# An MoE and BitNet feed-forward kernel: U's products, the copy of x and the first expert's weight cuts put elsewhere

**Profiler page.** The page is one execution under the profiler, slowest core; times in us unless marked ns, Lnnn a source line. Parts: engine busy times, 40 slices in busy tenths (PEclk is TensorE's granted clock), DMA queues, the critical chain, the costliest instruction groups (busy, mean ns, idle before and its releaser), DMA issues.

```text
span 411.7 us, 10642 instructions
## 1 busy us (share of the span) xinstructions
PE 319.7 (78%) x3149; PEld 246.5 (60%) x3150; DVE 279.1 (68%) x647; ACT 232.2 (56%) x495; POOL 127.1 (31%) x170
## 2 busy tenths in 40 slices
PE   4898090799999999899999999809987851865573
PEld 4365040688988988799888999804544320533452
DVE  2539972447875687567776555652666999779977
ACT  3365020349753676466655555543886998696272
POOL 7130001335554655555556555310000000551100
PEclk9995555699999999999999999965999996889598
DMA  6970576445433255322222233233000000021206
GB/s 204 409 250 13 168 266 230 143 131 140 107 88 67 40 153 143 53 52 43 50 48 43 40 53 53 24 82 138 0 2 0 0 2 0 1 77 53 76 0 205
DMA packets 29224, 37.52 MB, mean 91 GB/s; under 512 B 8022, under 2 KB 24598, under 8 KB 28950
## 3 DMA queue, kind: packets, MB, share of 16 engines
q1 hardware_dynamic: 21782, 26.55, 19.0%
q0 software_dynamic: 7424, 10.75, 13.5%
HBM read 24.25 MB, written 10.95 MB: 85 GB/s over the span
## 4 chain that ended last, share of the span: by engine, by line
PE 54%; DVE 20%; issue 12%; ACT 5%; DMA 4%; SPq 2%; POOLq 1%; POOL 1%; DVEq 1%; ACTq 0%; PEldq 0%
PE ps L1548 19%; PE ps L1530 17%; DVE peak L1310 4%; DVE early L1329 3%; PE ps L1582 2%; PE ps L1615 2%; PE ps L1412 2%; DVE early L1300 2%; DVE wdec L1300 2%; PE ps L1503 1%; DMA x_rows<-early,row_of_result 1%; DVE x_sb L1337 1%; PE ps L1573 1%; DMA early<-h_rows,row_now 1%; PE ps L1492 1%
## 5 line engine op out<-in xcount | busy, mean ns | idle before, releaser
L814 ACT ACTIVATE early<-ps,b_now 128x128 f32<-128x128 f32 x256 | 79.9, 363 | 72.7 <-PE ps L1530 68.6
L1530 PE MATMUL ps<-early,w_area 128*128 128x128 f16 x1536 | 93.5, 222 | 5.2 <-issue 3.9
L1530 PEld LDWEIGHTS ps<-early,w_area 128*128 128x128 f16 x1536 | 89.4, 99 | 9.5 <-issue 7.4
L1548 PE MATMUL ps<-w_area,early 128*128 128x256 f16 x768 | 91.8, 276 | 1.3 <-DVE early L1213 0.7
L1548 PEld LDWEIGHTS ps<-w_area,early 128*128 128x128 f16 x768 | 72.2, 99 | 14.6 <-DVE early L1213 2.5
L660 POOL DMA_INDIRECT x_rows<-early,row_of_result x32 | 51.9, 1623 | 56.7 <-DVE early L1222 35.9
L1213 DVE TENSOR_TENSOR early<-early 128x256 f16<-128x256 f32 x128 | 54.5, 426 | 4.4
L1211 DVE CAST early<-early 128x256 f16<-128x256 f32 x128 | 39.1, 305 | 20.7 <-ACT early L814 20.5
L1615 PE MATMUL ps<-h_tok,w1qT 128*128 128x512 f16 x128 | 31.9, 400 | 19.9 <-DVE early L1302 13.7
L1222 DVE SCALAR_TENSOR_TENSOR early<-ps,weight_now,peak 128x256 f32<-128x256 f32 x32 | 15.5, 484 | 39.5 <-PE ps L1548 39.5
L643 POOL DMA_INDIRECT early<-h_rows,row_now x32 | 32.6, 1017 | 25.1 <-POOL row_now L640 25.1
(11 more groups left out here) (235 smaller groups left out, 466.9 us busy)
## 6 DMA issues: line engine op xcount, KB each, us to landing
w_area<-in_L_ffn_W_dram SPq DMA_DIRECT2D x8, 1024.0 KB, 5.3
wdec<-in_L_cond_W_dec_dram SPq DMA_DIRECT2D x1, 3855.0 KB, 17.2
x_sb<-in_x_dram SPq DMA_DIRECT2D x4, 512.0 KB, 4.9
h_rows<-h_cut SPq DMA_DIRECT2D x4, 512.0 KB, 4.0
x_rows<-x_sb SPq DMA_DIRECT2D x1, 2048.0 KB, 9.9
wdec<-in_L_ffn_w_dram SPq DMA_DIRECT2D x2, 1024.0 KB, 7.0
x_sb<-x_rows SPq DMA_DIRECT2D x8, 256.0 KB, 4.7
h_cut<-early POOLq DMA_DIRECT2D x8, 256.0 KB, 2.3
```

What stands on the lines that cost most here:

```text
L814: ins = act.activation(g32[v][:, f * P:(f + 1) * P], hidden(f), ACT.Gelu, bias=b1_now[:, u, f:f + 1], scale=1.0 / W_SCALE)
L1530: ins = pe.matmul(dst, w[u][:, c * F + f * P:c * F + (f + 1) * P], xgT[v][:, (part_x * DC + c) * P:(part_x * DC + c + 1) * P], start=(m == ...
L1548: ins = pe.matmul(ps[:, 4 + v, 0:D], g[v][:, f * P:(f + 1) * P], w[u][:, WN + f * D:WN + (f + 1) * D], start=(f == 0 and m == 0), stop=(f ...
```

**Old kernel.**

- median of 3 runs: 411.37 us
- profiled execution: 413.54 us
- its span: 411.7 us
- PE / DVE / ACT / POOL busy: 319.7 / 279.1 / 232.2 / 127.1 us
- mean granted TensorE clock: 0.888 of full speed
- a high cut of a quarter of an expert's weights (L745, ACT): 1051 ns, x16 in all
- a low cut of a quarter (L1144, DVE): 1220 ns, x16 in all
- DMA of W_dec / x2's copy / each bit weight: 17.2 / 9.9 / 7.0 us from issue to landing

**Reference program.**

```python
# x: 2 x 1024 x 256 float32; E = 8 experts, F = 1024, top 2, capacity C = 1024 rows per expert; K = 30
h = relu(x @ w_down[b]) @ w_up[b] + x              # weights scaled by the condition
logits = h @ Wg; gates = softmax(logits)           # first and second choice per token
pos1, pos2 = places in the experts' queues         # cumulative sums over the 2048 tokens
xe[idx, pos] += h[token]                           # rows of each expert
ye = gelu(xe @ W1[e] + b1[e]) @ W2[e] + b2[e]
x2 = x + (w1 * ye[idx1, pos1] + w2 * ye[idx2, pos2])
U = (cond @ W_dec + b_dec).reshape(B, 257, K)      # W_dec: 128 x 7710
y = x2 @ (U[:, :-1] @ V) + U[:, -1] @ V
out = x2 + bit_linear(silu(depthwise_conv(bit_linear(y, w1))), w2)
```

**Modification.** U's products go from behind the table's products to ahead of them, behind the up projection. The increments of `rows_turned` stand right behind the table. The order of the sync engine's transfers changes: x2's copy ahead of the stores of h; U's store ahead of the bit weights; U's load behind the second expert's first load. The first expert's high cuts (ACT) and low cuts (DVE) are put among the relus and gate copies. GpSimd sums U's bias after the last result. The logits of block 1 go ahead of the down projection of block 3.

```diff
@@ sync engine
-            load_w1(0, 0)
+            sp.dma_start(raw[0][:, 0:WN].rearrange("p (c f) -> p c f", c=DC),
+                         W1[0].rearrange("(c p) f -> p c f", p=P)).then_inc(first_w1_in, 16)
...
+            for n in range(1, NBLK):
+                sp.wait_ge(tokens_in[n], 16)
+            sp.dma_start(x2_by_tile, x_sb[:, :, :]).then_inc(x_rows_out, 16)
...
             save_h(NBLK - 1)
-            sp.wait_ge(tokens_in[1], 16)
-            sp.wait_ge(tokens_in[2], 16)
-            sp.wait_ge(tokens_in[3], 16)
-            sp.dma_start(x2_by_tile, x_sb[:, :, :]).then_inc(x_rows_out, 16)
-            sp.wait_ge(u_summed, 4)
-            sp.wait_ge(u_bias_summed, 1)
-            load_bitnet()
-
             sp.wait_ge(u_evacuated, 4)
             for b in range(B):
                 sp.dma_start(u_rows[b].rearrange("(k q r) -> q k r", q=4, r=UN),
                              u_evac[b:97 + b:32, :, :]).then_inc(u_out, 16)
-            sp.wait_ge(u_out, 16 * B)
-            for b in range(B):
-                sp.dma_start(uT[:, b, :, :], u_rows[b].rearrange("(c p k) -> p c k", c=DC, p=P)).then_inc(u_in, 16)
+            sp.wait_ge(u_bias_summed, 1)
+            load_bitnet()
 
             sp.wait_ge(rows_gathered[0], 16)
             sp.wait_ge(plan_done, 1)
             second = fields(sp, 0, NEXT, AFTER)
             with sp.If(second[NEXT_TILES - NEXT] > 0):
                 load_w1(second[0].with_bounds(min_val=0, max_val=E - 1), 1)
+            sp.wait_ge(u_out, 16 * B)
+            for b in range(B):
+                sp.dma_start(uT[:, b, :, :], u_rows[b].rearrange("(c p k) -> p c k", c=DC, p=P)).then_inc(u_in, 16)
@@ GpSimd
             gather(0, 0, 0)
 
-            pool.wait_ge(u_in, 16 * B)
-            pool.wait_ge(small_in, 16 * 5)
-            for b in range(B):
-                pool.tensor_tensor(u_sum[:, b, :, :], uT[:, b, :, :], bdecT[:, :, :], ALU.add).then_inc(u_biased, 1)
...
             pool.sem_inc(results_all_added, 1)
+            pool.wait_ge(u_in, 16 * B)
+            pool.wait_ge(small_in, 16 * 5)
+            for b in range(B):
+                pool.tensor_tensor(u_sum[:, b, :, :], uT[:, b, :, :], bdecT[:, :, :], ALU.add).then_inc(u_biased, 1)
@@ ScalarE
+            act.wait_ge(first_w1_in, 16)
+            act.sem_inc(expert_in[0], 16)
+            cut_hi(0, 0)
+            cut_hi(0, 1)
             relu(1)
             evac_x(3)
             act.wait_ge(gate_summed, 1)
             act.activation(gate_up[0:H, :, :].rearrange("p b e -> p (b e)"), ps[0:H, 6, 0:B * E], ACT.Copy).then_inc(gate_done, 1)
+            act.wait_ge(expert_in[0], 32)
+            cut_hi(0, 2)
             relu(2)
+            cut_hi(0, 3)
             relu(3)
 
-            act.wait_ge(expert_in[0], 32)
-            for step in range(Q):
-                cut_hi(0, step)
@@ VectorE
             evac_x(3)
...
+            def cut_first_lo(step):
+                dve.wait_ge(w_high_cut, step + 1)
+                cut_lo(0, step)
+
+            cut_first_lo(0)
             copy_x_gate(2)
+            cut_first_lo(1)
+            cut_first_lo(2)
             copy_x_gate(3)
+            cut_first_lo(3)
...
-            dve.wait_ge(w_high_cut, Q)
-            for step in range(Q // 2):
-                cut_lo(0, step)
-
...
             dve.wait_ge(u_out, 16 * B)
             evac_xg(0, 0)
-            for step in range(Q // 2, Q):
-                cut_lo(0, step)
@@ TensorE
             down(2)
             logits(0)
+            logits(1)
             down(3)
-            for n in range(1, NBLK):
-                logits(n)
+            logits(2)
+            logits(3)
...
             for j in range(4, PAIRS):
                 up(j)
 
+            pe.wait_ge(wdec_in, 16)
+            pe.wait_ge(cond_spread, B + 1)
+            pe.wait_ge(h_done, 6)
+            for n in range(NU // 4):
+                for q in range(4):
+                    m = n * 4 + q
+                    ins = pe.matmul(ps[32 * q:32 * (q + 1), n, 0:UN], cond32[:, :], wdec[:, m * UN:(m + 1) * UN], start=True, stop=True)
+                ins.then_inc(u_summed, 1)
+            pe.wait_ge(h_done, PAIRS)
+            pe.matmul(ps[0:K, 6, 0:B], wdec[:, D * K:(D + 1) * K], condT[:, :], start=True, stop=True).then_inc(u_bias_summed, 1)
+
             pe.wait_ge(b1_turned, 2)
             for c in range(2):
                 pe.wait_ge(one_hots_made, c + 1)
                 for i in range(NT):
                     last = pe.matmul(ps[:, 7, 0:NS], hot_lo[:, c, :, i], hot_tok[:, c, :, i], start=(c + i == 0), stop=(c == 1 and i == NT - 1))
             last.then_inc(places_summed, 1)
-
-            pe.wait_ge(wdec_in, 16)
-            pe.wait_ge(cond_spread, B + 1)
-            pe.wait_ge(h_done, PAIRS)
-            for n in range(NU // 4):
-...
+            pe.sem_inc(rows_turned[0], 1)
+            pe.sem_inc(rows_turned[1], 1)
...
             pe.wait_ge(u_evacuated, 4)
             pe.wait_ge(u_bias_done, 1)
-            pe.sem_inc(rows_turned[0], 1)
-            pe.sem_inc(rows_turned[1], 1)
             turn_tile(0, 0)
```

More of the change, by code:

```diff
@@ L299, in moe_bitnet_program @@
         bit_weights_in = sem("bit_weights_in")
+        first_w1_in = sem("first_w1_in")
         expert_in = [sem(f"expert_in{n}") for n in range(2)]
@@ L1050, in _, with cut_lo @@
             evac_x(3)
+            def cut_lo(u, step):
+                dve.scalar_tensor_tensor(out=w_lo[u][:, bass.ds(step * CK, CK)], in0=raw[u][:, bass.ds(step * CK, CK)], scalar=W_SCALE,
+                                         in1=w_hi[u][:, bass.ds(step * CK, CK)], op0=ALU.mult, op1=ALU.subtract).then_inc(w_low_cut, 1)
+            def cut_first_lo(step):
+                dve.wait_ge(w_high_cut, step + 1)
+                cut_lo(0, step)
+            cut_first_lo(0)
             copy_x_gate(2)
+            cut_first_lo(1)
+            cut_first_lo(2)
             copy_x_gate(3)
+            cut_first_lo(3)
             def make_h(j):
@@ L1141, in _ @@
                                      op0=ALU.add, op1=ALU.add).then_inc(table_done, 1)
-            def cut_lo(u, step):
-                dve.scalar_tensor_tensor(out=w_lo[u][:, bass.ds(step * CK, CK)], in0=raw[u][:, bass.ds(step * CK, CK)], scalar=W_SCALE,
-                                         in1=w_hi[u][:, bass.ds(step * CK, CK)], op0=ALU.mult, op1=ALU.subtract).then_inc(w_low_cut, 1)
-            dve.wait_ge(w_high_cut, Q)
-            for step in range(Q // 2):
-                cut_lo(0, step)
             def running_sum(a, pair, n):
```

**Outcome.** The edit saved 2.5% of the run time.

The changed kernel took 401.21 us (median of 4 runs, 399.61 to 402.94) against 411.44 us (411.14 to 412.07) for the kernel before: ratio 0.9749, 95% interval 0.9712 to 0.9785. That is 10.2 us less by the medians and 10.3 by the ratio. The profiled execution took 399.61 us (span 397.9); that of before took 413.54. One run of the experiments, of 410.49 us, fell in a slower state of the chip and is left out of the time and the ratio given for its kernel.

The account below looks back on a forecast made before the run. The prediction took one chain to bound the kernel where the change acts: table, first gather, first tile. Its terms, 9.3 + 2.7 = 12 us, gave 399.4 us, between 396.5 and 403.5.

Parts of the forecast that it names:

- with the buffers freed by the table: First gather, behind the table: issued some 6 us earlier, at about 57.2 us instead of 63.30.
- The size of the first gather's gain: First tile: first hidden products begin near 62.5 us instead of 71.86, a gain of 9.3 us.
- VectorE's plan of the tiles: VectorE, ahead of the first tile: loses two low cuts of 1.22 us, ready at about 60 us instead of 62.6.
- The second gather: Second gather: issued about 63.6 us, lands near 66.5, hidden behind the first products; TensorE's idle 2.71 us goes, about 2.7 gained.
- The credit for that stall: Second gather: without its wait for U's load and bias, TensorE's idle 2.71 us goes, about 2.7 us gained.
- The cuts in idle time: Front: four cuts each on ScalarE (1.05 us) and VectorE (1.22 us), placed where both are partly idle, delay 0 to 0.5 us.
- The logits' order: Front: the new order of logits gives about 0.4 us back.
- The bias sum at the end: End of the kernel: the bias sum of 0.78 us hides behind x2's loads of 4.7 us.
- traffic that lengthens the gather: First gather: landed 6.6 us after issue among x2's copy and bit weights; with the copy done, 3.5 to 4 us.
- The clock as the way to the other side: Loop: some three more tiles at the lower clock, about 4.5 us each, end at about 413 us; chance of slower 0.03.

**Why the prediction was right in time and not in every reason.**

Forecast were 399.4 us, between 396.5 and 403.5, and a faster kernel; measured were 401.21 us against 411.44 before, 10.3 us less by the ratio. The direction, the range and the place of the gain (the table to the second tile) held. The account of what caused it did not hold in every step, and that the total came near is in part luck: two terms were off by more than 2 us each, in opposite directions.

- **The main cause: nothing in the first two tiles waits for U any longer.** Three waits hung on U in the kernel before: the first gather (through the increments behind U's copy), VectorE's copy of the first turned rows (it waits for U's store, whose source lies under the low halves of gelu), and the second gather (GpSimd sums U's bias ahead of it). With U's products ahead of the table, its small store ahead of x2's copy and the bit weights, and its load between them, but all else as before, the kernel took 403.04 us against 413.06: ratio 0.9763, 9.8 of the 10.3 us. With the products alone moved it took 409.90 against 413.22, 3.2 us, because the store of 60 KB still stood behind the bulk and landed at 66.5 us. The place of U's store and load was worth the other 6.6 us. In the traces some 1.6 us of that is VectorE's wait for the store; the rest is the second tile, whose stall fell from 3.44 to 0.60 us, and whose first result products ran at the higher clock.
- **The step that failed: "with the buffers freed by the table" the gather goes out 6 us earlier, and that is gained.** The forecast held that the first tile waits for the table and the gather alone. With the increments alone behind the table the gather was issued 5.1 us earlier and the kernel took 413.11 us against 413.22. VectorE waited 7.37 us for U's store. The wait was not seen in the profile before, because both ended within 0.3 us (rows turned by TensorE from 69.93, the load behind the store issued at 70.21) and the profile names only one releaser. It stood in the code, and the forecast did not follow it.
- **The size of the first gather's gain: 9.3 us forecast, 6.4 measured.** The forecast added a gather issued 6.1 us earlier and 2.5 to 3 us shorter, which is 8.6 to 9.1 us and not 9.3. The gather was issued at 58.28 and not 57.2: the table came 0.64 us later instead of at the same time, and from the table to the issue it took 1.19 us instead of 0.75. It took 5.1 us to the turning and not 3.5 to 4, while the 2 MB of bit weights were still arriving (378 GB/s, DMA share 1.00, between 58 and 62 us). VectorE's plan of the tiles was ready at 61.2 us instead of 60, still ahead of the rows. The first hidden products began at 65.44 instead of 62.5.
- **The second gather: 2.7 us forecast, about 4.9 measured.** The stall did go. With it went a loss that the forecast left out: in the kernel before, the clock fell from 1.00 to a mean of 0.61 of full speed behind the gap, and the first result products took 4.38 us; without the gap they took 2.79 us at 1.00. All eight traces agree: behind stalls of 2.71, 3.44 and 4.59 us these products took 4.38, 3.85 and 4.49 us, behind stalls of 0 to 0.65 us 2.78 or 2.79. The first hidden products also took 4.66 instead of 5.29 us. These three (2.7, 1.6 and 0.6 us) make 4.9 us, and the lead grew from 6.4 to 11.35 us by the second result. The two mis-sized terms erred in opposite directions, by 2.9 and by 2.2 us. That is luck, and it is why the sum came out near.
- **The credit for that stall.** The forecast gave it to the move of the bias sum, and in the changed kernel that is how it goes: U's load is issued at 64.79 us, 0.25 us ahead of a second gather that no longer waits for it. But the move is not the only way. With the sum put back between the gathers, and U's load issued early (56.36 us), TensorE stalled 0.65 us and the kernel took 403.43 us against 413.06 (ratio 0.9785, its interval overlaps the change's). With U's store and load early and the sum in its old place, the stall was 0.60 us. Either is enough to remove most of it.
- **The cuts in idle time: 0 to 0.5 us of delay forecast, 1.6 measured, and given back.** VectorE's low cuts pushed the gate copies of the last two blocks back; from the copy of the third block of x to the copy of the logits it took 13.74 us with them and 12.12 without. With all cuts back in their old place the kernel took 402.03 us against 413.22, ratio 0.9745 (0.9682 to 0.9807) beside 0.9749: no gain and no loss that the runs can tell. In the traces the table came 1.64 us earlier without them and the stretch from the table to the last add grew by 2.17 us.
- **The logits' order: 0.4 us forecast, about 0.5 read.** The reading is the front without the cuts (12.12 us) against the front before (12.65); no run changed the order alone. The bias sum at the end took 2.42 us instead of 0.78, but hidden it was, as forecast: from the last indirect add to the first convolution sum it took 79.02 to 80.67 us in the three traces with the sum at the end and 80.17 to 80.85 in the five others.
- **x2's copy.** The forecast held it to be traffic that lengthens the gather. With only the copy put back behind the stores of h, the first gather took 8.3 us instead of 5.1 and the kernel 404.27 us against 413.22, ratio 0.9794; the difference of 1.8 us from the changed kernel is likely but the intervals overlap. The copy alone is not the reason: in the kernel with U's store and load ahead of the bit weights it stood just as late, beside as much traffic, and the gather took 5.8 us.
- **The clock as the way to the other side** did not come to pass: from the second result products to the last indirect add it took 181.3 us before and 180.8 after.

The Trainium skill, "DMA: Bandwidth & Descriptors", section "Queues, rings and completion order", says that each DMA engine takes the descriptors of one queue in ring order. By that rule a 60 KB store takes its turn behind the copy and the bit weights that were issued ahead of it, and the traces agree: issued at 56.63 behind the bulk it needed 9.9 us, issued at 51.41 ahead of it 4.5 us.

**What to carry to other kernels.**

When two waits stand ahead of the same instruction, the profile shows the later one only; read the code for all of them and look up when each was fulfilled, before one is priced as a gain. A small transfer that something waits for belongs ahead of bulk transfers in the same queue, and what that order is worth has to be read at every engine that waits: here most of it came through the second gather and not through the first. Work placed in an engine's idle gaps is free only if it ends before the next piece of the critical chain arrives, at the duration that it has there (here 1.94 us for a cut that took 1.22 elsewhere).

**What the runs showed of the hardware that was not expected.**

- The time of one indirect gather of 128 rows, from issue to the turning of its rows, was 3.7 us at 109 GB/s of traffic (58 to 62 us of the kernel with only the increments moved) and 4.4 to 8.3 us in the seven other traces, with the copy or the bit weights beside it. The traffic alone does not give the time: with 267 GB/s from 58 to 62 us and 388 from 62 to 66 it took 5.8 us (U's store and load ahead of the bit weights), with 263 and 370 GB/s 8.3 us (x2's copy put back). Two windows, of the shortest and of the longest:

```profile
58.00:62.00 4.00, 2.83 (x27) 0.84 (x18) 3.52 (x25) 1.85 (x4) 1.15 (x1) 0.86 0.30 109
```

```profile
62.00:66.00 4.00, 0.00 (x0) 0.00 (x0) 0.00 (x0) 0.00 (x0) 0.49 (x2) 0.50 1.06 370
```

- The issue of a transfer can itself hold up the sync engine: in the kernel with only U's products ahead, that of the second bit weight took 3.71 us right behind x2's copy and the first bit weight (0.58 us in the kernel before, where the copy had been issued 10 us earlier), and U's store had to wait for it.
- A low cut of 1.22 us took 1.94 and 1.97 us in two places where it met a subtraction of GpSimd, and in one meeting that subtraction took 1.92 us instead of 1.15 (with the cuts put back, each of these subtractions took 1.14 or 1.15 us). The Trainium skill, "GPSIMD Engine Reference", section "1. Specifications", lists GpSimd's SBUF interfaces (SBUF is the on-chip memory) as shared with VectorE, with contention where VectorE's instruction has two SBUF inputs. The low cut has two, and the trace agrees.
- The event "third block of x copied" fell between 15.09 and 16.22 us in the eight traces, and traces of kernels with the same front differ in it by up to 0.9 us. Absolute times in two traces can therefore differ by about 1 us for no reason of the kernel's, and intervals from a common event are the better measure.
